# Zero-padding the small products of a router and biases to 128 rows and columns, with a new order of all engines

### Which function is being tuned?

```python
h = layernorm(x) * (1 + ca) + sa
# attention: per head, S is 8x8
S = S * exp(w_t) + (S a_t) b_t + v_t k_t;  o_t = S r_t
x = x + ga * ((groupnorm(o) * gn_w + gn_b) * g @ W_o.T + b_o)
h = layernorm(x) * (1 + cb) + sb
logits = relu(h @ Wr1 + br1) @ Wr2 + br2          # 128 -> 32 -> 8
tg, ti = top_k(softmax(logits), 2);  tg = softmax(tg / 2)
out = silu(h @ Ws1 + bs1) @ Ws2 + bs2
for e in range(8):
    w = sum(tg * (ti == e))
    out += w * (silu(h @ We1[e] + be1[e]) @ We2[e] + be2[e])
x = x + gb * out
```

### Which lines change?

All operands of the small products are made 128 rows and columns: the host pads the weights and biases with zeros, and the ones that add a bias are now a padded column (the router's hidden unit 32 gets bias 1, the gates' column 8 is filled with 1). The table's times, and with them the order of every engine, are new.

```diff
@@ the order: a few of the lines of PLAN @@
-    "act_h2": [131.03, 159.68, 182.18, 203.49],
+    "act_h2": [130.78, 157.45, 179.83, 202.13],
...
-    "pe_rt_hidden": [130.84, 160.68, 182.68, 204.75],
-    "pe_rt_logit": [133.85, 161.81, 185.59, 205.88],
-    "pe_rt_turn": [145.65, 169.07, 189.72, 210.97],
+    "pe_rt_hidden": [130.59, 158.22, 180.52, 202.64],
+    "pe_rt_logit": [135.41, 159.34, 181.68, 203.76],
+    "pe_rt_turn": [143.75, 165.05, 187.9, 209.67],
...
-    "pe_turn2": [130.39, 159.27, 181.77, 201.64],
+    "pe_turn2": [130.14, 155.98, 179.41, 201.72],
...
-    "sp_store": [164.83, 182.29, 205.91, 223.78],
+    "sp_store": [165.32, 184.97, 202.24, 222.48],
@@ -256,15 +256,15 @@
         cond_act = sb("cond_act", [128, 1])
         mod = sb("mod", [128, 6])
         gates = sb("gates", [128, 2, 128])
-        bo = sb("bo", [1, 128])
-        ga_bo = sb("ga_bo", [1, 128])
-        ones_row = sb("ones_row", [1, 128])
+        bo = sb("bo", [128, 128])
+        ga_bo = sb("ga_bo", [128, 128])
+        ones_row = sb("ones_row", [128, 128])
         one_half = sb("one_half", [128, 1])
-        wr1 = sb("wr1", [128, ROUTER])
-        wr2 = sb("wr2", [ROUTER + 1, EXPERTS])
+        wr1 = sb("wr1", [128, 128])
+        wr2 = sb("wr2", [128, EXPERTS])
         w1 = sb("w1", [128, EXPERTS + 1, HIDDEN])
         w2 = sb("w2", [128, EXPERTS + 1, HB, 128])
-        be2 = sb("be2", [EXPERTS + 1, 128])
+        be2 = sb("be2", [128, 128])
         ones_hd = sb("ones_hd", [128, 128])
         center = sb("center", [128, 128])
         ident = sb("ident", [128, 128])
@@ -323,7 +323,7 @@
         ab_rn = two("ab_rn", [128, HEADS])
         gn_inv = sb("gn_inv", [128, OWN, HEADS])
         xn2 = sb("xn2", [128, OWN, 128])
-        rt_h = sb("rt_h", [ROUTER + 1, OWN, N])
+        rt_h = sb("rt_h", [128, OWN, N])
         rt_lg = sb("rt_lg", [128, OWN, EXPERTS])
         rt_top = sb("rt_top", [128, OWN, EXPERTS])
         rt_ix = sb("rt_ix", [128, OWN, 8], U32)
@@ -341,8 +341,8 @@
         rt_b = sb("rt_b", [128, OWN, EXPERTS])
         rt_half = sb("rt_half", [128, OWN, EXPERTS])
         rt_lead = sb("rt_lead", [128, OWN, EXPERTS])
-        rt_w = sb("rt_w", [128, OWN, EXPERTS])
-        rt_wt = sb("rt_wt", [EXPERTS + 1, OWN, N])
+        rt_w = sb("rt_w", [128, OWN, 128])
+        rt_wt = sb("rt_wt", [128, OWN, N])
         acc = x_tok[:, 0:OWN, :]
 
 
@@ -644,15 +644,17 @@
                     pe.wait_ge(ev("h2_ready"), own(t) + 1)
                     if t == PRE:
                         pe.wait_ge(ev("small_loaded"), 64)
-                    mm(ps_turn[0:ROUTER, :], wr1[:, :], h2[:, own(t), :]).then_inc(ev("rt_hid"), 1)
+                    mm(ps_turn, wr1[:, :], h2[:, own(t), :]).then_inc(ev("rt_hid"), 1)
                 if step == "pe_rt_logit":
                     pe.wait_ge(ev("rt_relu"), own(t) + 1)
                     mm(ps_logit, rt_h[:, own(t), :], wr2[:, :]).then_inc(ev("rt_logit"), 1)
                 if step == "pe_rt_turn":
+                    if t == PRE:
+                        pe.wait_ge(ev("pconst"), 2)
                     pe.wait_ge(ev("rt_step"), own(t) * RT_STEPS + 15)
 
                     pe.wait_ge(ev("rt_copied"), own(t) + 1)
-                    mm(ps_turn[0:EXPERTS, :], rt_w[:, own(t), :], ident[:, :]).then_inc(ev("rt_turned"), 1)
+                    mm(ps_turn, rt_w[:, own(t), :], ident[:, :]).then_inc(ev("rt_turned"), 1)
                 if step == "pe_hidden":
                     n_ = own(t) * (EXPERTS + 1) + part
                     if n_ == 0:
@@ -787,10 +789,8 @@
                     act.wait_ge(ev("ln2_turned"), own(t) + 1)
                     act.activation(h2[:, own(t), :], ps_turn, ACT.Identity, bias=mod[:, 3:4], scale=mod[:, 4:5]).then_inc(ev("h2_ready"), 1)
                 if step == "act_rt_relu":
-                    if t == PRE:
-                        act.wait_ge(ev("pconst"), 2)
                     act.wait_ge(ev("rt_hid"), own(t) + 1)
-                    act.activation(rt_h[0:ROUTER, own(t), :], ps_turn[0:ROUTER, :], ACT.Relu, bias=vec[0:ROUTER, BR1:BR1 + 1])\
+                    act.activation(rt_h[:, own(t), :], ps_turn, ACT.Relu, bias=vec[:, BR1:BR1 + 1])\
                         .then_inc(ev("rt_relu"), 1)
                 if step == "act_rt_logit":
                     act.wait_ge(ev("rt_logit"), own(t) + 1)
@@ -804,7 +804,7 @@
                     act.activation(rt_ut[:, own(t):own(t) + 1], rt_u[:, own(t):own(t) + 1], ACT.Tanh, scale=-0.25).then_inc(ev("rt_tanh2"), 1)
                 if step == "act_rt_copy":
                     act.wait_ge(ev("rt_turned"), own(t) + 1)
-                    act.activation(rt_wt[0:EXPERTS, own(t), :], ps_turn[0:EXPERTS, :], ACT.Copy).then_inc(ev("rt_wt_ready"), 1)
+                    act.activation(rt_wt[:, own(t), :], ps_turn, ACT.Copy).then_inc(ev("rt_wt_ready"), 1)
                 if step == "act_silu":
                     n_ = own(t) * (EXPERTS + 1) + part
                     wait(act, "y_mm", n_ - 1)
@@ -843,8 +843,8 @@
 
             for step, t, part in steps("pool"):
                 if step == "pool_ones":
-                    pool.memset(rt_h[:, :, :], 1.0)
-                    pool.memset(rt_wt[:, :, :], 1.0)
+                    pool.memset(rt_w[:, :, EXPERTS:EXPERTS + 1], 1.0)
+                    pool.memset(rt_w[:, :, EXPERTS + 1:], 0.0)
                     pool.iota(iota_i[:, :], pattern=[[1, EXPERTS]], base=0, channel_multiplier=0).then_inc(ev("low_done"), 1)
                     pool.wait_ge(ev("low_done"), 7)
                     pool.tensor_copy(iota_f[:, :], iota_i[:, :]).then_inc(ev("pconst"), 1)
@@ -1043,7 +1043,7 @@
                         dve.tensor_tensor(w_out[:, :], w_in[:, 7, :], gates[:, 0, :], ALU.mult).then_inc(ev("gates_ready"), 1)
                     if part == 4:
                         dve.wait_ge(ev("small_loaded"), 64)
-                        dve.tensor_tensor(ga_bo[:, :], bo[:, :], gates[0:1, 0, :], ALU.mult).then_inc(ev("gates_ready"), 1)
+                        dve.tensor_tensor(ga_bo[:, :], bo[:, :], gates[:, 0, :], ALU.mult).then_inc(ev("gates_ready"), 1)
                 if step == "dve_edge":
                     dve.wait_ge(ev("h1_ready"), PRE)
                     dve.tensor_scalar(h1[1][:, 0:1], h1[0][:, HALF:HALF + 1], vec[:, FLAG:FLAG + 1], None, ALU.mult).then_inc(ev("h1_edge"), 1)
@@ -1246,7 +1246,7 @@
                 if step == "dve_rt_w":
                     dve.wait_ge(ev("rt_tanh2"), m + 1)
                     dve.wait_ge(ev("rt_step"), m * RT_STEPS + 8)
-                    dve.scalar_tensor_tensor(out=rt_w[:, m, :], in0=rt_lead[:, m, :], scalar=rt_ut[:, one], in1=rt_half[:, m, :],
+                    dve.scalar_tensor_tensor(out=rt_w[:, m, 0:EXPERTS], in0=rt_lead[:, m, :], scalar=rt_ut[:, one], in1=rt_half[:, m, :],
                                              op0=ALU.mult, op1=ALU.add).then_inc(ev("rt_step"), 1)
                 if step == "dve_expert":
                     n_ = m * (EXPERTS + 1) + part
@@ -1276,21 +1276,25 @@
     def a(name):
         return np.asarray(inputs[name])
 
+    def square(m):
+
+        return np.pad(m, ((0, 128 - m.shape[0]), (0, 128 - m.shape[1])))
+
     attn = "L0_attn_"
     w = np.stack([a(attn + "W_" + p).T for p in PROJ + ["o"]], axis=1)
     vec = np.zeros((128, VECS), np.float32)
     for i, p in enumerate(PROJ):
         vec[:, MIX0 + i] = a(attn + "x_" + p)
     vec[:, GNW], vec[:, GNB] = a(attn + "gn_w"), a(attn + "gn_b")
-    vec[:ROUTER, BR1] = a("L0_ffn_br1")
+    vec[:ROUTER, BR1], vec[ROUTER, BR1] = a("L0_ffn_br1"), 1.0
     be1 = np.concatenate([a("L0_ffn_be1"), a("L0_ffn_bs1")[None]])
     vec[:, BE1:] = be1.reshape((EXPERTS + 1) * HB, 128).T
     shared = {
-        "w": w, "wmod": a("L0_wmod"), "bo": a(attn + "b_o")[None], "wr1": a("L0_ffn_Wr1"),
-        "wr2": np.concatenate([a("L0_ffn_Wr2"), a("L0_ffn_br2")[None]]),
+        "w": w, "wmod": a("L0_wmod"), "bo": square(a(attn + "b_o")[None]), "wr1": square(a("L0_ffn_Wr1")),
+        "wr2": square(np.concatenate([a("L0_ffn_Wr2"), a("L0_ffn_br2")[None]]))[:, :EXPERTS],
         "w1": np.concatenate([a("L0_ffn_We1"), a("L0_ffn_Ws1")[None]]).transpose(1, 0, 2),
         "w2": np.concatenate([a("L0_ffn_We2"), a("L0_ffn_Ws2")[None]]).reshape(EXPERTS + 1, HB, 128, 128).transpose(2, 0, 1, 3),
-        "be2": np.concatenate([a("L0_ffn_be2"), a("L0_ffn_bs2")[None]]),
+        "be2": square(np.concatenate([a("L0_ffn_be2"), a("L0_ffn_bs2")[None]])),
     }
     order = ["x", "w", "vec", "cond", "wmod", "bo", "wr1", "wr2", "w1", "w2", "be2"]
     x, cond = a(attn + "x"), a("L0_c")
```

More of the change, by code:

```diff
@@ L49 @@
 PLAN = {
-    "act_center": [123.08, 148.23, 171.63, 192.3],
+    "act_center": [123, 145.33, 167.63, 191.55],
     "act_cond": [3.67],
[L52 to L58, removed]
-    "act_h2": [131.03, 159.68, 182.18, 203.49],
@@ L60 @@
[L60 to L80, removed]
[6 rows of a table removed]
-    "dve_aggr": [13.34, 13.48, 13.62, 13.76, 13.9, 17.96, 18.1, 18.24],
@@ L88 @@
```

(175 more changed lines are left out.)

### What did one profiled run look like?

How to read it: one execution, slowest core, us unless ns; L and a number is a source line. 1 busy time by engine, 2 the same in 40 slices (tenths; PEclk the granted TensorE clock), 3 DMA queues, 4 the chain that set the end, 5 groups by cost and what they waited for, 6 DMA issues and landing times.

```text
span 240.6 us, 4525 instructions; the slowest of 8 cores (231.0 to 240.6 us)
## 1 busy us (share of the span) xinstructions
PE 197.3 (82%) x1276; PEld 170.2 (71%) x1276; DVE 148.8 (62%) x616; ACT 119.4 (50%) x319; POOL 124.7 (52%) x221
## 2 busy tenths in 40 slices
PE   1339789899986789744968899999999899979994
PEld 1238778798874289412755797998998679769893
DVE  5391245514979996699989987895798152413222
ACT  2456969585551223100010542995579368934561
POOL 6001558889999999989987980282022000000000
PEclk9999899999999779985595589999999799965998
DMA  5699004454614462652155034505100000000000
GB/s 153 174 392 300 14 4 121 114 150 119 166 46 128 124 176 58 166 146 71 28 156 166 3 81 121 152 0 138 51 0 3 11 0 4 0 0 12 3 0 11
DMA packets 21448, 21.44 MB, mean 89 GB/s; under 512 B 2726, under 2 KB 20784, under 8 KB 21168
## 3 DMA queue, kind: packets, MB, share of 16 engines
q1 hardware_dynamic: 20992, 20.77, 30.3%
q10 hardware_dynamic: 432, 0.39, 0.6%
HBM read 6.21 MB, written 0.26 MB: 27 GB/s over the span
## 4 chain that ended last, share of the span: by engine, by line
PE 40%; ACT 7%; issue 6%; POOL 4%; DVE 4%; SPq 4%; DMA 2%; POOLq 0%; ACTq 0%; DVEq 0%
PE bank L512 40%; ACT late L813 4%; SPq L502 2%; SPq L494 2%; ACT L813 2%; DVE terms L1142 1%; DMA ops<-send 1%; DVE bank L1149 1%; DMA moves<-send 1%; POOL mul L879 1%; POOL o_terms L972 1%; ACT L768 1%; POOL mul L878 0%; DVE terms_kq L1094 0%; ACT late L788 0%
## 5 line engine op out<-in xcount | busy, mean ns | idle before, releaser
L813 ACT ACTIVATE late<-bank,vec 128x128 f32<-128x128 f32 x144 | 40.9, 377 | 16.2 <-PE bank L512 16.1
L512 PE MATMUL bank<-late,w 128*128 128x128 f32 x288 | 42.3, 301 | 0.0
L512 PE MATMUL bank<-w,late 128*128 128x128 f32 x288 | 39.4, 286 | 3.3 <-ACT late L813 3.1
L512 PEld LDWEIGHTS bank<-late,w 128*128 128x128 f32 x288 | 38.8, 213 | 2.1 <-issue 1.4
L512 PEld LDWEIGHTS bank<-w,late 128*128 128x128 f32 x288 | 35.8, 198 | 5.8 <-ACT late L813 4.9
L512 PE MATMUL bank<-mul,ones_hd 128*128 128x128 f32 (+2 forms) x72 | 30.0, 521 | 11.3 <-POOL mul L879 7.7
L1149 DVE TENSOR_REDUCE bank<-terms 128x8 f32<-128x72 f32 x128 | 29.7, 232 | 2.9
L1142 DVE TENSOR_TENSOR terms<-bank,moves 128x64 f32<-128x64 f32 x128 | 28.1, 220 | 4.5 <-DMA moves<-send 1.8
L512 PEld LDWEIGHTS bank<-mul,ones_hd 128*128 128x128 f32 x72 | 13.3, 225 | 19.8 <-POOL mul L879 9.9
L972 POOL TENSOR_TENSOR o_terms<-state_own,moves 128x512 f32<-128x512 f32 x8 | 12.2, 1531 | 28.1 <-DVE state_own L1155 18.5
L512 PE MATMUL bank<-h,w_prev 128*128 128x128 f32 x96 | 22.3, 320 | 3.6 <-DVE r_rank L1071 2.2
(11 more groups left out here) (170 smaller groups left out, 326.1 us busy)
## 6 DMA issues: line engine op xcount, KB each, us to landing
ops<-send SPq DMA_DIRECT2D x64, 128.0 KB, 2.4
w<-in_w SPq DMA_DIRECT2D x2, 2304.0 KB, 12.4
moves<-send SPq DMA_DIRECT2D x32, 128.0 KB, 2.4
moves<-send SPq DMA_DIRECT2D x32, 64.0 KB, 2.0
x_tok<-in_x SPq DMA_DIRECT2D x2, 256.0 KB, 5.0
late<-in_w SPq DMA_DIRECT2D x2, 256.0 KB, 6.0
late<-in_wmod ACTq DMA_DIRECT2D x1, 256.0 KB, 5.6
out<-x_tok SPq DMA_DIRECT2D x4, 64.0 KB, 1.6
```

The source lines that it names most:

```text
L512: return pe.matmul(out, lhs_t, rhs, start=start, stop=stop)
L813: act.activation(hid[n_ % 2][:, m, :], ps_ffn[n_ % 3][:, m * N:(m + 1) * N], ACT.Silu, bias=vec[:, BE1 + part * HB + m:BE1 + part * HB + m ...
```

### What were the times without the change?

| | before |
|---|---|
| median of 3 runs | 241.69 us (241.24 to 257.74) |
| the profiled execution, its time | 242.35 us |
| its span on the slowest core (7) | 240.6 us |
| spans of cores 0 to 7 | 231.0, 239.5, 236.3, 236.9, 237.9, 238.1, 236.6, 240.6 us |
| granted clock, mean, of cores 0 and 7 | 0.941 and 0.891 |
| TensorE busy on core 7 | 197.3 us, 82% |
| VectorE, ScalarE, GpSimd busy | 148.8, 119.4, 124.7 us |
| chain of waits, share of matmuls | 40% |

### Did it help?

The edit saved 3.9% of the run time.

The changed kernel takes 232.57 us (median of 4, 231.53 to 233.25) against 241.95 us for the kernel before: a ratio of 0.9607, 95% interval 0.9549 to 0.9665, so 3.9% faster.

A forecast was written before the change was run, and what follows sets the result against it. The prediction took TensorE to bound the kernel from about 150 us to the end. It summed 241.7 - 2.5 (clock) - 2.7 (products) + 0 (order) = 236.5 us, with 231.5 to 241.5 in 8 cases of 10.

The forecast's parts named there:

- the two terms that the prediction counted for padding: On TensorE from about 150 us to the end: 2.5 us from the granted clock and 2.7 us from the small products.
- the order: New order of the engines before 150 us: worth 0 give or take 2 us, with no row giving a sign.
- The clock: Core 7, 212 to 223 us: about 5.2 us lost at low granted clock; half counted as regained, 2.5 us.
- The products: Small products on TensorE made full-size: 0.8 to 1.0 us saved per tile, 2.7 us for three tiles.
- The strongest opposite way: New TensorE idle gap late, one core ten more microseconds at half clock: about 244 to 247 us; slower had chance 0.06.

### Why was the prediction right, and where it fell short?

**The way and the range.** Forecast were 236.5 us, 231.5 to 241.5, and a gain of over 2% as likeliest. Measured were 232.57 us, 3.9% faster: inside the range, 1.1 us above its low end. The gain is 9.4 us where 5.2 were summed.

**The main cause.** The small products were dear in two ways, and padding ended both. They held TensorE longer than full-size ones, since at each change of shape a weight load of 0.1 us isn't hidden; and with them the granted clock fell to half speed late in the run, on seven of eight cores. Padding alone, in the old order, took the kernel to 237.09 us (2.0% faster, 1.1 to 2.9); the new order alone to 241.05 (0.8%, 0.4 to 1.2); both to 232.57 (3.9%). So the two terms that the prediction counted for padding, 5.2 us, are borne out by the 2.0%, or 4.9 us; the other 1.9% came from a step that it put at nothing, the order, once the products were full. That the time still lies in the range is due to the width of the range.

**The clock: the loss was seen, its cause and share were not.** I saw core 7 at a granted clock of 0.53 from 212 to 223 us, about 5.2 us lost, and counted half of it back, 2.5 us, since the idle gap in front of the second norm's transpose stayed. The whole of it came back: about 5 us on core 7, 3.1 in the mean core. In the kernel before seven of eight cores fell late. In the three kernels with all five products full none of 24 did, with the old order or the new; in the four others with some or all small, 17 of 30 did. With padding alone and the idle times unchanged (0.31 and 1.59 us), the eight matmul instructions behind the gap took 1.16 us instead of 2.08. The gap I held to be the cause is at most a condition. These counts are of one profiled execution of each kernel, but the mean granted clock of all compared executions agrees: 0.916 before (19 executions beside the experiments), 0.930 with the padding alone (4), 0.937 and 0.936 in the two kernels with order and padding (3 and 4). Which product matters isn't settled: with only the two biases small six of eight cores fell, with only the router's three small five of six. Nor is the count a simple measure: with all five small in the new order just two of eight fell. The Trainium skill, page "TensorE: Matmul & The Clock Gate", section "What's actually happening", says that the gate is set by how busy TensorE has been recently. The two idle gaps before the fall were the same with small and with padded products here, so they alone don't decide it; what it is in the small products isn't shown.

**The products: right for the old order, too small for the new.** I took 0.8 to 1.0 us per tile, 2.7 for three. With the padding alone, the three stretches from the second output product (the one behind the group norm) to the last bias product of the experts, against the core of before whose clock didn't fall, shrank by 0.5, 0.9 and 1.2 us: 2.6 us together. In the new order one tile bound by TensorE shrank by 1.7 us (25.05 to 23.36). What was left out is that the full-size matmuls on both sides of a small product also take 0.1 us more (beside the nine-row one 0.99 and 1.00 us for eight instructions, from start to start, beside the padded one 0.89 and 0.89); in the old order part of the gain went into waits for other engines, as TensorE's idle time in the three stretches grew by 0.6 us.

**The order: the step that failed.** I gave it 0 give or take 2 us, as one term that adds to the padding. It doesn't add. With full products it took the kernel from a ratio of 0.980 to 0.961, 237.09 to 232.57 us; with small ones only from 1 to 0.992. In the profiled executions with full products the mean core gained 3.0 us (232.3 to 229.2), of which 2.7 lie between the first output product and the last bias product, at the same idle time of TensorE in both orders (7.3 us) and nearly the same count of matmul instructions (724 and 722). So the matmuls themselves took less time. Between the first and the second output product 33 of them were issued at half clock in the old order and 16 in the new; at 0.11 us more for each (2.08 against 1.16 us for eight) that is an estimate of 1.9 us; the rest isn't traced. The clock was low there for less time too: the mean loss between 120 and 150 us went from 5.8 to 3.3 us, and was 3.6 in a second kernel with order and padding. With small products the early loss in the new order was 6.4 us. Part of the difference is a collision: on seven of eight cores the normalization xn on VectorE began just too late to get in ahead of a product of GpSimd, and took 2.5 to 2.8 us instead of 0.34 to 1.14. Making the two bias products small again in the changed kernel brought it back on all eight (2.5 us and more), and one wait that kept GpSimd behind xn removed it, with 2.0 us of the stretch. What keeps the clock up between 120 and 150 us in the new order with full products wasn't tried.

**The strongest opposite way** was a new idle gap with a longer stretch at half clock, for 244 to 247 us. It didn't come; the changed kernel runs at full clock from 150 us to the last products on every core.

**A loss not foreseen.** The first own output product starts 1.7 us later in the mean than before (129.3 us, from 127.6), and 2.0 us later with padding alone. The larger loads (three operands are now 64 KB each) aren't needed for it: the new order with the small operands is 2.2 us late too. It isn't traced.

**The spread of the cores is hardly a part of it.** In the two profiled executions the cores end within 9.6 us of each other before and within 2.9 after, and I read the clock on the slowest. Over the compared executions this difference is small: before they end 3.9 to 8.4 us apart (19 executions), after 2.9 to 5.0 (3), and the slowest core lies 2.6 us above the mean before and 2.0 after. Nearly all of the gain is in the mean core, 238.2 to 228.5 us.

### What carries over to other kernels?

On a TensorE-bound stretch read what a small product costs from the starts of the full-size ones around it, not from its own duration. Here zero-padding to 128 by 128 cost no matmul time, hid the loads and kept the clock up late in the run. When cores of one kernel end far apart, compare their granted clock in the same late window before anything else, and look at several executions before the distance is counted as a gain. An order laid out by planned times holds for those durations: measure order and durations together, and where a VectorE operation and a long GpSimd one fall side by side, fix their order by a wait rather than by a few tenths of a microsecond.
